# Attention with key bounds per head instead of per four heads, full-width norm stationaries, and key copies on ScalarE

## The edit

A constant `LOOK` = 3 replaces the distance of four heads. The keys, norms and bounds of heads 0 to 2 now come ahead of the loop, and the loop prepares head h + 3 in heads 0 to 12. Every head has a bound of its own, made by VectorE right after the last norm of that head and sent by one DMA; the first score of a head waits for that head's DMA alone. The stationary operand of the norm matmuls is 128 columns of `pick` where it was 16, so that their output has 128 partitions, of which 16 are read. In the loop all four key copies of a head are ScalarE's; ahead of it they still alternate. Ahead of the loop, the last query norms come after the sums of the rotary part.

```diff
+LOOK = 3
...
-    m.pick = sb("pick", [128, 31], BF16)
+    m.pick = sb("pick", [128, 143], BF16)
...
-    m.ps_nq = ps("ps_nq", [16, 1024])
+    m.ps_nq = ps("ps_nq", [128, 1024])
...
-    return r // 2 if head_of(u) < H - 4 and r in (1, 3, 5, 7) else None
+    return r // 2 if head_of(u) < H - LOOK and r in (1, 3, 5, 7) else None
...
-    return (r - 10) // 2 if head_of(u) < H - 4 and r in (10, 12, 14, 16) else None
+    return (r - 10) // 2 if head_of(u) < H - LOOK and r in (10, 12, 14, 16) else None
+
+
+def key_count(s, h, n):
+
+    return s.act if n % 2 or h >= LOOK else s.dve
...
-    for g in range(4):
-        e.wait_ge(*s.dve.at("bound", g))
-        for h in range(4 * g, 4 * g + 4):
-            e.dma_start(out=m.qpe[64:65, h, :], in_=m.bnd[h:h + 1, :]).then_inc(*s.bound_in.dma(g))
+    for h in range(H):
+        e.wait_ge(*s.dve.at("bound", h))
+        e.dma_start(out=m.qpe[64:65, h, :], in_=m.bnd[h:h + 1, :]).then_inc(*s.bound_in.dma(h))
...
-        e.wait_ge(*(s.act if n % 2 else s.dve).at("k", h, n))
+        e.wait_ge(*key_count(s, h, n).at("k", h, n))
         if h:
             e.wait_ge(*s.pe.at("k norms", h - 1, n))
...
-    for h in range(4):
+    for h in range(LOOK):
         for n in range(4):
             key_squares(h, n)
...
         if i >= 4 and key_step(i - 4) is not None:
-            key_squares(head_of(i - 4) + 4, key_step(i - 4))
+            key_squares(head_of(i - 4) + LOOK, key_step(i - 4))
...
+            if h in (3 - LOOK, 7 - LOOK):
+
+                g = 2 if h == 3 - LOOK else 3
                 e.wait_ge(*s.pe.at("k", 4 * g - 5, 3))
                 e.dma_start(out=m.wuk[g % 2][:, :, :], in_=d.w_uk[g, :, :, :]).then_inc(*s.wuk_in[g % 2].dma(g))
...
     def query_norms(h):
         t.wait_ge(*s.act.at("q squares", h))
         for n in range(2):
-            i = t.matmul(m.ps_nq[:, n * 512:(n + 1) * 512], m.pick[:, 15 - h:31 - h], m.qsq[h % 2][:, n * 512:(n + 1) * 512],
-                         start=(h == 0), stop=False)
+            i = t.matmul(m.ps_nq[:, n * 512:(n + 1) * 512], m.pick[:, 15 - h:143 - h], m.qsq[h % 2][:, n * 512:(n + 1) * 512],
+                         start=(h == 0), stop=(h == H - 1))
         i.then_inc(*pe.up("q norms", h))
...
@@ -581,37 +586,42 @@
         t.wait_ge(*s.pool.at("k squares", h, n))
         t.wait_ge(*s.act.at("k pe squares"))
         sl = slice(n * 512, (n + 1) * 512)
-        t.matmul(out, m.pick[:, 15 - h:31 - h], m.ksq[:, sl], start=True, stop=False)
-        t.matmul(out, m.pick[0:64, 15 - h:31 - h], m.kpe_sq[:, sl], start=False, stop=True).then_inc(*pe.up("k norms", h, n))
-
-    for h in range(5):
-        if h < 4:
-            for n in range(4):
-                j = 4 * h + n
-                if j >= 2:
-                    t.wait_ge(*(s.act if j % 2 else s.dve).at("k", (j - 2) // 4, (j - 2) % 4))
-                project_keys(h, n, m.ps_k[j % 2][:, :])
-            if h == 0:
-                query_norms(H - 1)
-                t.wait_ge(*s.dve.at("q pe sums", 7))
-                for n in range(8):
-                    i = t.matmul(m.ps_nq[:, n * 128:(n + 1) * 128], m.qs[:, n, :], m.iden[:, :], start=False, stop=(n % 4 == 3))
-                i.then_inc(*pe.up("q norms"))
-        if h:
-            for n in range(4):
-                j = 4 * (h - 1) + n
-                if j >= 4:
-                    t.wait_ge(*s.dve.at("k max", h - 2, n))
-                key_norms(h - 1, n, m.ps_q[j % 4][0:16, :])
+        t.matmul(out, m.pick[:, 15 - h:143 - h], m.ksq[:, sl], start=True, stop=False)
+        t.matmul(out, m.pick[0:64, 15 - h:143 - h], m.kpe_sq[:, sl], start=False, stop=True).then_inc(*pe.up("k norms", h, n))
+
+    def first_keys(h):
+        for n in range(4):
+            j = 4 * h + n
+            if j >= 2:
+                t.wait_ge(*key_count(s, (j - 2) // 4, j % 2).at("k", (j - 2) // 4, (j - 2) % 4))
+            project_keys(h, n, m.ps_k[j % 2][:, :])
+
+    def first_norms(h):
+        for n in range(4):
+            if h:
+                t.wait_ge(*s.dve.at("k max", h - 1, n))
+            key_norms(h, n, m.ps_q[n][:, :])
+
+    first_keys(0)
+    t.wait_ge(*s.dve.at("q pe sums", 7))
+    for n in range(8):
+        t.matmul(m.ps_nq[0:16, n * 128:(n + 1) * 128], m.qs[:, n, :], m.iden[:, :], start=False, stop=False)
+    query_norms(H - 1)
+    for h in range(1, LOOK):
+        first_keys(h)
+        first_norms(h - 1)
+    first_norms(LOOK - 1)
 
 
     for i in range(NU + 2):
         if i < NU:
             h, sl, kc, a0 = head_of(i), slot_of(i), block_of(i), start_of(i)
-            if i % (4 * UNITS) == 0:
-                t.wait_ge(*s.bound_in.at(h // 4))
+            if i % UNITS == 0:
+                t.wait_ge(*s.bound_in.at(h))
             if i >= 3:
                 t.wait_ge(*s.act.at("exp", i - 3))
+            elif i == 2:
+                t.wait_ge(*s.dve.at("k max", LOOK - 1, 3))
             t.matmul(m.ps_s[i % 3][:, a0:512], m.kno[h % KRING][:, kc * 128:(kc + 1) * 128],
                      m.q[:, h, sl * 512 + a0:(sl + 1) * 512], start=True, stop=False)
             t.matmul(m.ps_s[i % 3][:, a0:512], m.kpe[:, kc * 128:(kc + 1) * 128],
@@ -620,21 +630,20 @@
             continue
         u = i - 2
         h, kc, a0, b = head_of(u), block_of(u), start_of(u), pass_of(u) % 2
-        n = key_step(u)
         if n is not None:
-            hk = h + 4
             if n:
-                t.wait_ge(*(s.dve if n % 2 else s.act).at("k", hk, n - 1))
+                t.wait_ge(*s.act.at("k", hk, n - 1))
             elif h:
                 t.wait_ge(*s.dve.at("k max", hk - 1, 3))
             project_keys(hk, n, m.ps_f[:, :])
         n = norm_step(u)
         if n is not None:
             if n:
-                t.wait_ge(*s.dve.at("k max", h + 4, n - 1))
+                t.wait_ge(*s.dve.at("k max", hk, n - 1))
             else:
-                t.wait_ge(*s.act.at("k", h + 4, 3))
-            key_norms(h + 4, n, m.ps_f[0:16, :])
+                t.wait_ge(*s.act.at("k", hk, 3))
+            key_norms(hk, n, m.ps_f[:, :])
         t.wait_ge(*(s.pool.at("masked", u) if is_masked(u) else s.act.at("exp", u)))
...
 
     def key_max(h, n, ps):
         v.wait_ge(*s.pe.at("k norms", h, n))
-        j = 4 * (h % 4) + n
-        v.reduce_max(m.kmx[:, j:j + 1], ps, AX.X).then_inc(*dve.up("k max", h, n))
-
-    def bound(g):
+        v.reduce_max(m.kmx[:, n:n + 1], ps, AX.X).then_inc(*dve.up("k max", h, n))
+
+    def bound(h):
 
         k2, z, r, w = m.kmx[:, 16:17], m.kmx[:, 17:18], m.kmx[:, 18:19], m.kmx[:, 19:20]
         after()
-        v.reduce_max(k2, m.kmx[:, 0:16], AX.X).then_inc(*dve.up("k max of", g))
-        after()
-
-        v.tensor_scalar(z.bitcast(I32), k2.bitcast(I32), 0.5, ROOT_BITS, ALU.mult, ALU.add).then_inc(*dve.up("root guess", g))
-        after()
-        v.reciprocal(r, z).then_inc(*dve.up("over guess", g))
-        after()
-        v.scalar_tensor_tensor(w, k2, r, z, ALU.mult, ALU.add).then_inc(*dve.up("root", g))
-        after()
-        if g:
-            v.wait_ge(*s.bound_in.at(g - 1))
+        v.reduce_max(k2, m.kmx[:, 0:4], AX.X).then_inc(*dve.up("k max of", h))
+        after()
...
+        after()
+        if h:
+            v.wait_ge(*s.bound_in.at(h - 1))
         else:
             v.wait_ge(*s.act.at("q length"))
-        v.tensor_scalar(m.bnd[:, :], m.qn[:, :], w, -0.51, ALU.mult, ALU.mult).then_inc(*dve.up("bound", g))
-
-    for h in range(5):
-        if h < 4:
-            for n in (0, 2):
-                key_rows(h, n, m.ps_k[0][:, :])
+        v.tensor_scalar(m.bnd[:, :], m.qn[:, :], w, -0.51, ALU.mult, ALU.mult).then_inc(*dve.up("bound", h))
+
+    def first_bound(h):
+        for n in range(4):
+            key_max(h, n, m.ps_q[n][0:16, :])
+        bound(h)
+
+    for h in range(LOOK):
+        for n in (0, 2):
+            key_rows(h, n, m.ps_k[0][:, :])
         if h:
-            for n in range(4):
-                key_max(h - 1, n, m.ps_q[n][0:16, :])
-    bound(0)
+            first_bound(h - 1)
+    first_bound(LOOK - 1)
...
     for u in range(NU):
         h = head_of(u)
-        n = key_step(u)
-        if n in (0, 2):
-            key_rows(h + 4, n, m.ps_f[:, :])
         if last_of(u):
             normalise(pass_of(u))
         n = norm_step(u)
         if n is not None:
-            key_max(h + 4, n, m.ps_f[0:16, :])
-            if n == 3 and h % 4 == 3:
-                bound(h // 4 + 1)
+            key_max(h + LOOK, n, m.ps_f[0:16, :])
+            if n == 3:
+                bound(h + LOOK)
...
-    for h in range(4):
+    for h in range(LOOK):
         for n in (1, 3):
             key_rows(h, n, m.ps_k[1][:, :])
         if h == 0:
             a.activation(m.kpe_sq[:, :], m.kpe[0:64, :], AF.Square).then_inc(*act.up("k pe squares"))
-            a.wait_ge(*s.pe.at("q norms"))
-            a.activation(m.qn[:, :], m.ps_nq[:, :], AF.Sqrt).then_inc(*act.up("q length"))
+            a.wait_ge(*s.pe.at("q norms", H - 1))
```

(43 more changed lines are left out.)

## What the kernel has to compute

```python
def _L0_attn_ref(x, w_dq, g_q, w_uq, w_dkv, w_kr, g_kv, w_uk, w_uv, w_o):
    B, S, DIM = (2, 2048, 2048); H = 16
    NOPE, ROPE, VD = (128, 64, 128); QKD = NOPE + ROPE
    ...
    q = rmsnorm(x @ w_dq, g_q) @ w_uq                 # x: 4 x 2048 x 2048, layer-normed
    q_nope, q_pe = (q[..., :NOPE], q[..., NOPE:])     # per head
    kv = rmsnorm(x @ w_dkv, g_kv)
    k_nope = (kv @ w_uk).reshape(b, s, H, NOPE)
    v = (kv @ w_uv).reshape(b, s, H, VD)
    k_pe = (x @ w_kr)[:, :, None, :]                  # one for all heads
    q_pe = apply_rope(q_pe, cos, sin)
    k_pe = apply_rope(k_pe, cos, sin)
    scores = (q_nope . k_nope + q_pe . k_pe) * QKD ** -0.5
    attn = jax.nn.softmax(causal(scores), axis=-1)
    return (attn @ v) @ w_o

x = x + _L0_attn_ref(_layernorm(x), ...)
x = x + _L0_ffn_ref(_layernorm(x), ...)               # hidden size 5632
```

## Baseline

| | before |
|---|---|
| time, median of 3 runs | 1895.3 us (1893.46 to 1896.19) |
| the profiled execution | 1894.31 us; span of its slowest core 1892.8 us |
| spans of the 8 cores | 1883.0 to 1892.8 us |
| TensorE matmuls, busy | 1699.1 us, 90% of the span |
| VectorE, busy | 686.4 us, 36% |
| ScalarE, busy | 428.3 us, 23% |
| GpSimd, busy | 224.0 us, 12% |
| mean clock granted to TensorE | 0.97 of full speed |

### Profiler output for the unedited kernel

The page is one execution under the profiler, slowest core; times in us unless marked ns, Lnnn a source line. Parts: engine busy times, 40 slices in busy tenths (PEclk is TensorE's granted clock), DMA queues, the critical chain, the costliest instruction groups (busy, mean ns, idle before and its releaser), DMA issues.

```text
span 1892.8 us, 23891 instructions; the slowest of 8 cores (1883.0 to 1892.8 us)
## 1 busy us (share of the span) xinstructions
PE 1699.1 (90%) x8520; PEld 784.2 (41%) x8520; DVE 686.4 (36%) x918; ACT 428.3 (23%) x695; POOL 224.0 (12%) x448
## 2 busy tenths in 40 slices
PE   0996796988878798879999999999999999999996
PEld 0553333323433343334444444444444444444443
DVE  4565436243444344345433222222322222324222
ACT  2343323534444344542220000000000000000000
POOL 1000003033323333220000000000000000101011
PEclk9998899898999899999999999999999999999998
DMA  9546000300102110234464434343443435567552
GB/s 187 143 120 156 1 1 1 56 1 12 23 12 34 23 22 14 48 94 188 155 229 146 166 134 176 135 163 149 144 168 134 177 135 178 175 222 236 166 159 67
DMA packets 34978, 215.15 MB, mean 114 GB/s; under 512 B 5296, under 2 KB 5296, under 8 KB 13232
## 3 DMA queue, kind: packets, MB, share of 16 engines
q1 hardware_dynamic: 23840, 164.33, 24.5%
q0 software_dynamic: 11024, 49.29, 12.1%
HBM read 219.86 MB, written 16.78 MB: 125 GB/s over the span
## 4 chain that ended last, share of the span: by engine, by line
PE 76%; DVE 9%; issue 5%; DMA 4%; ACT 2%; POOL 2%; SPq 1%; DVEq 0%; ACTq 0%; POOLq 0%
PE ps_gate__57 L1065 8%; PE ps_up__58 L1065 8%; PE ps_up__60 L1065 8%; PE ps_gate__59 L1065 8%; DVE rec L824 4%; PE ps_f__49 L575 2%; DMA sup_c__7<-s_up_t 2%; PE ps_cx__46 L641 2%; PE ps_cq__28 L497 2%; PE ps_sm__48 L642 1%; PE ps_v__31 L497 1%; PE ps_y__65 L1119 1%; PE ps_y__67 L1119 1%; PE ps_y__63 L1119 1%; PE ps_y__61 L1119 1%
## 5 line engine op out<-in xcount | busy, mean ns | idle before, releaser
L1138 DVE TENSOR_SCALAR ring<-stg 128x2048 bf16<-128x2048 int32 x132 | 156.9, 1220 | 158.9 <-PE ps_y__68 L1119 123.7
L1065 PE MATMUL ps_gate__57<-h2T,ring 128*128 128x512 bf16 x704 | 155.7, 379 | 1.4 <-ACT h2T L1198 1.3
L1065 PE MATMUL ps_up__58<-h2T,ring 128*128 128x512 bf16 x704 | 155.7, 379 | 0.0
L1065 PE MATMUL ps_gate__59<-h2T,ring 128*128 128x512 bf16 x704 | 155.5, 379 | 0.0
L1065 PE MATMUL ps_up__60<-h2T,ring 128*128 128x512 bf16 x704 | 155.5, 379 | 0.0
L1014 POOL DMA_DIRECT2D y<-y x28 | 15.7, 559 | 870.3 <-DVE y L1185 870.0
L1168 DVE SCALAR_TENSOR_TENSOR act<-ps_up__60,sup_c__7,gate 128x1024 bf16<-128x1024 f32 x22 | 28.3, 1284 | 226.1 <-PE ps_up__60 L1065 226.1
L1168 DVE SCALAR_TENSOR_TENSOR act<-ps_up__58,sup_c__7,gate 128x1024 bf16<-128x1024 f32 x22 | 28.2, 1284 | 221.0 <-PE ps_up__58 L1065 221.0
L403 POOL TENSOR_TENSOR p<-p,mask__3 128x64 bf16<-128x64 bf16 x256 | 78.5, 308 | 251.5 <-ACT p L960 241.7
L1065 PEld LDWEIGHTS ps_gate__57<-h2T,ring 128*128 128x128 bf16 x704 | 68.8, 98 | 84.2 <-issue 1.7
L1065 PEld LDWEIGHTS ps_up__60<-h2T,ring 128*128 128x128 bf16 x704 | 69.0, 98 | 83.0
(11 more groups left out here) (299 smaller groups left out, 2635.0 us busy)
## 6 DMA issues: line engine op xcount, KB each, us to landing
stg<-wg SPq DMA_DIRECT2D x44, 1024.0 KB, 7.2
stg<-wu SPq DMA_DIRECT2D x44, 1024.0 KB, 5.0
stg<-wd SPq DMA_DIRECT2D x44, 1024.0 KB, 6.5
x<-x_own SPq DMA_DIRECT2D x8, 1024.0 KB, 11.1
x<-x_oth SPq DMA_DIRECT2D x8, 1024.0 KB, 6.5
wo_sb<-w_o POOLq DMA_DIRECT2D x16, 512.0 KB, 6.1
x1t<-x_own SPq DMA_DIRECT2D x8, 1024.0 KB, 5.1
x_scr<-x1t POOLq DMA_DIRECT2D x8, 1024.0 KB, 4.5
```

The lines of the kernel that those rows point to most:

```text
L1065: i = t.matmul(pp[:, nt * 512:(nt + 1) * 512], m.ring[g % RING][:, c * 128:(c + 1) * 128], m.h2T[:, c:c + 1, nt * 512:(nt + 1) * 512], sta ...
L1138: v.tensor_scalar(m.ring[i % RING][:, :], m.stg[i % STG][:, :], -128.0, None, ALU.add).then_inc(*dve.up("cast", i))
```

## On the chip

New time over old: 0.9722, so faster.

The kernel takes 1842.35 us after the change (median of 4 runs, 1841.05 to 1842.60) and 1894.52 us before (4 runs): 0.9722 times as long, 95% interval 0.9706 to 0.9739, or 52.2 us less.

What follows compares the result with a forecast made beforehand. The prediction took TensorE to bound the attention loop, standing still at a few places. Savings of 6.5 + 24 + 14 + 6 + 3 = 53.5 us from the time before gave 1841 us, range 1820 to 1859.

Steps and rivals of the forecast that it cites:

- Group borders: Attention loop, between head groups: a border costs 8.0 us; bounds arriving two heads early save 24 us over three borders.
- Key copies: Attention loop: TensorE's wait for copies behind VectorE's reciprocal goes when ScalarE makes them; 14 us over twelve heads.
- the discount for ScalarE: Key copies in the loop: only 1.2 of the 1.65 us a head counted as saved, since ScalarE also has exponentials.
- join the exponentials: Key copies moved to ScalarE queue with its exponentials, so 1.2 of 1.65 us a head was counted.
- Prologue: Before the attention loop: first scores no longer wait for the whole group's bound to travel; about 6.5 us saved.
- the scores follow the norms at once: End of prologue: bounds of heads 0 and 1 travel earlier, so first scores start right after norms; about 6.5 us.
- moves, and does not save: Fourth head's keys and norms, about 6 us of TensorE, leave the prologue but come back in head 12; no gain.
- Wide stationary: Norm matmuls: half the price of changing the stationary's shape saved, about 0.5 us a head, 6 us, plus 3 in query norms.
- The way to the other side: First pass: ScalarE limits it, TensorE waits over 4.2 us more in each of 13 heads, about 1897 us; slower given 0.02.

## Review

### Why the prediction was right, and where its terms were not

The forecast was 1841 us, and 1842.35 us was measured. The main cause of the gain is that two standstills of TensorE in the attention loop went away: the one at each group border, where the first score waited for a bound that had just been made, and the one at the start of each head, where a key copy stood behind VectorE's reciprocal. With bounds for four heads put back (and the other parts kept) the kernel took 1864.9 us, 22.5 us more; with the copies put back alone it took 1861.1 us, 18.8 us more. The prediction named both and had the mechanism right. The sizes of its terms were off in both directions, and that the sum was within 2 us is partly luck, because these cancelled. By stages, as means of the eight cores:

- **Group borders, forecast 24 us, measured 22.** The three second passes that ended at a border took 68.5 us together and now take 46.2. The forecast came from one border of the slowest core, 8.0 us; over all cores a border cost 7.2 us.
- **Key copies, forecast 14 us over twelve heads, measured 18 in the first passes of eleven.** The step that failed is the discount for ScalarE: 1.2 us of the 1.65 us wait were counted, because the copies "join the exponentials". ScalarE had room: after the change TensorE waits for its copies 2.2 us in the whole loop, 0.2 us at most. With the copies put back, first passes are 1.64 us longer. That this equals the wait counted is chance. The 1.65 us were a mean of three waits of 1.9 us and one of 0.9 us right behind a border; with bounds for four heads kept, moving the copies shortens a first pass away from a border by 2.05 us (10.0 to 7.9), and with a bound for each head a new wait of TensorE, described below, takes 0.4 us of it back.
- **The clock, not in the forecast.** Before the change, 23 of the 88 first passes of heads 1 to 11 took 11.3 us instead of 10.0. On the slowest core, the six stretches around such passes were granted a clock of 0.85, and one around a pass of 10.0 us 1.00. Two of these stretches of the kernel before (window, its length, busy time and instructions by engine, granted clock, DMA share, GB/s):

```profile
455.80:465.80 10.00, 7.93 (x50) 4.21 (x49) 5.38 (x5) 3.78 (x10) 5.16 (x10) 1.00 0.31 53
481.40:492.80 11.40, 9.52 (x50) 4.78 (x49) 5.38 (x5) 4.00 (x10) 5.20 (x11) 0.85 0.26 47
```

  The chain of waits in the second of them:

```profile
481.46 3.37 DVE rec L824
...
485.53 0.69 DVE kno L785
486.22 0.14 issue
486.36 1.49 PE ps_f__49 L575 x4
...
489.12 1.46 PE ps_f__49 L575 x4
...
491.73 0.87 PE ps_f__49 L575 x4
```

  Four key matmuls take 0.87 us at the upper level of the clock (2.4 GHz), and 1.5 us after TensorE had stood 1.9 us for the copy, most of it at the lower level (1.2 GHz). That was 3.9 us of the 21.9 that the first passes lost, on average over the cores. Why these falls went is open. With a bound for each head but the copies back on VectorE, no first pass shows one, with the wide stationary (1861.1 us) or the narrow one (1866.8 us). But there TensorE stood 1.9 us in one piece in one of the eleven heads, and 1.3 to 1.5 us in the others, because a wait for a mask came first; before the change it stood 1.9 us in nine of the eleven, and 23 of these 72 standstills brought a fall. So the missing borders may be the reason, or the shorter standstill, or the moment at which it comes. Nor does a fall need a standstill of about 7 us nearby: after the change the clock was granted 0.50 from 418.3 to 424.9 us on the slowest core, and TensorE had stood 2.1 us at most since the first keys. Behind each border the clock fell too. Before the change the wait for the copy hid that; with the copies moved and the borders kept, the first passes of heads 4 and 8, right behind a border, took 8.5 to 9.4 us instead of 7.9. So one cannot give these 3.9 us to one part of the change.
- **Prologue, forecast 6.5 us net, measured 4.2.** The prologue became 10.0 us shorter and head 12, which now prepares a head, 5.8 us longer. The step that failed is "the scores follow the norms at once" with nothing else moved: a bound for each head puts a chain of five steps on VectorE between the keys, and TensorE waits for it. VectorE's timeline of the kernel after, in the prologue (columns as in TensorE's timeline):

```profile
405.04 0.68 DVE L798 TENSOR_REDUCE kmx__20<-ps_q__39 16x1 f32<-16x512 f32 x1
405.82 0.15 DVE L804 TENSOR_REDUCE kmx__20<-kmx__20 16x1 f32<-16x4 f32 x1
...
407.37 0.74 DVE L817 TENSOR_SCALAR bnd__22<-qn,kmx__20 16x1024 bf16<-16x1024 f32 x1 [0.18 <-DVE kmx__20 L811]
408.04 0.67 DVE L794 CAST kno<-ps_k__40 128x512 bf16<-128x512 f32 x1
```

  and TensorE at that place:

```profile
408.86 1.02 PE L580 MATMUL ps_k__40<-kvT,wuk 128*128 128x512 bf16 x4 [2.09 <-DVE kno L794]
```

  The copy of head 2's first keys waits behind the bound of head 0, and TensorE stands 2.1 us; it stands 1.6 us once more at the loop's third unit. That the fourth head "moves, and does not save" was nearly right: with four heads prepared ahead again the stage was 1.9 us longer (prologue and first pass 9.2 and -0.5, head 12 -6.3 us; rest of the loop -0.5).
- **Wide stationary, forecast 3 us in the query norms and 6 in the loop, measured 2.9 and 2.** The prediction took the 0.09 us by which a norm matmul is longer than its neighbour for a price of changing the shape, and counted half of it, because the second norm matmul of a pair keeps 64 rows; that was read rightly. The chain of waits of the kernel after, a norm step and the matmul behind it, all 512 wide:

```profile
455.54 0.22 PE ps_s__42 L627
455.76 0.22 PE ps_f__49 L589
455.98 0.32 PE ps_f__49 L590
456.30 0.32 PE ps_cx__46 L650
```

  The first norm matmul now takes 0.22 us (0.31 before); the second, with 64 rows, and the full one behind it still take 0.32. The score matmul with 65 rows (the first line) pays nothing. The Trainium skill, "TensorEngine Tiling (Array Packing)", section "Key Properties", says that a change of the tiling mode drains TensorE; the trace agrees in that 0.10 us are paid at each change to and from 64 rows, and does not show that this is a drain. The step that failed is counting TensorE's 0.36 us a head (four steps of 0.09) and more as time: a second pass became 0.17 us shorter (15.6 to 15.5 us), with narrow norms put back it was 15.6 again, and meanwhile the wait for `reduce_max` between the norm steps went from 0.59 to 0.66 us a head (7.1 us in 12 waits, 8.6 in 13). What took the rest was not isolated.
- **A new cost, not in the forecast.** The bound of each head is made by VectorE in the second pass, and while it is written GpSimd's mask stands. From the timelines of the kernel after, VectorE and GpSimd:

```profile
489.92 0.74 DVE L817 TENSOR_SCALAR bnd__22<-qn,kmx__20 16x1024 bf16<-16x1024 f32 x1 [0.18 <-DVE kmx__20 L811]
...
489.98 0.85 POOL L408 TENSOR_TENSOR p<-p,mask__3 128x64 bf16<-128x64 bf16 x1 [0.24 <-ACT p L968]
```

  A mask alone takes 0.31 us; this one 0.85, and it ends the wait of TensorE's next context matmul (0.55 us). All 256 masks took 83.3 us instead of 78.5. The Trainium skill, "SBUF — State Buffer", section "Who interferes with whom", says that VectorE and GpSimd share one pair of ports under an exclusive lock; the trace agrees in that the mask ends 0.2 us after the bound does. First passes take 8.3 us after the change and, away from borders, 7.9 with bounds for four heads; over eleven heads, with the two longer ones behind borders, the per-head bound gives back 2.8 us. The mask's delay fits that: TensorE now waits 0.3 to 0.5 us for a mask at the start of a first pass, and in head 5, where it doesn't, the first pass takes 7.9 us after the change too. That the delay is the whole of it was not tried.

The way to the other side that the prediction feared, ScalarE limiting the first pass with all four copies and the kernel at about 1897 us, did not come: TensorE never waits more than 0.2 us for ScalarE's copies.

### What to carry to other kernels

A wait for something small that is made just before it is needed (a bound, a scale) is best removed by making it per consumer and well ahead, not by making it faster: here 22 us at three places of 412 us of attention. When a copy that TensorE needs stands behind a long instruction of its engine, look at the place in the queue before the duration: a copy of 0.69 us cost 1.65 us a head behind a reciprocal of 3.4 us. When adding up such terms, price each on the mean of all cores, and look for TensorE's clock behind every standstill: 23 first passes here took 1.3 us more than their wait explains.

### What the runs showed of the hardware that was not expected

- Before the change TensorE's granted clock fell behind 23 of 72 standstills of 1.9 us in first passes, and behind each one at a border (5.8 to 7.4 us). In two kernels with a bound for each head and VectorE's copies it fell behind none of 16 of 1.9 us and none of 160 of 1.3 to 1.5 us; what decides is not shown. The stretch of five heads from 520 to 630 us of the kernel after is granted 1.00 throughout; four heads of the kernel before (541 to 654 us), with one border and two such falls, 0.94.
- A matmul of 512 columns takes 0.10 us more (0.32 for 0.22 us) when its stationary has 64 rows and that of the matmul before it 128, and the next full one pays again; a stationary of 65 rows between full ones pays nothing (0.22 us). One of 16 columns behind full ones took 0.31 us.
- A mask of 128x64 on GpSimd took 0.85 us instead of 0.31 when VectorE wrote a 16x1024 bound at the same time.
